# Scores of a second graph-attention layer: from an extended weight matrix, or from products of the projected tiles

### What is the reference?

```python
def _L1_gnn_ref(x, adj, W, a1, a2):
    h = jnp.einsum('bnf,hfo->bhno', x, W)
    s1 = jnp.einsum('bhno,ho->bhn', h, a1)
    s2 = jnp.einsum('bhno,ho->bhn', h, a2)
    e = jax.nn.leaky_relu(s1[..., :, None] + s2[..., None, :], negative_slope=ALPHA)
    mask = (adj > 0)[:, None, :, :]
    attn = jax.nn.softmax(jnp.where(mask, e, NEG_INF), axis=-1)
    h_prime = jnp.einsum('bhnm,bhmo->bhno', attn, h)
    B, H, N, Fo = h_prime.shape
    return jnp.transpose(h_prime, (0, 2, 1, 3)).reshape(B, N, H * Fo)
...
x = _layernorm(x + _L0_gnn_ref(x, adj, L0_gnn_W_l, L0_gnn_W_r, L0_gnn_a), axis=-1)
x = _layernorm(x + _L1_gnn_ref(x, adj, L1_gnn_W, L1_gnn_a1, L1_gnn_a2), axis=-1)
```

### What does the change do?

The 16 columns of W1 times the vectors go, with the stages that compute them, and the copy of the scores from `ps_high`. In their place GpSimd multiplies each projected tile by both vectors (`products1`, 1,024 elements in each partition), into buffers that lie where `ev` and `prod1` are, and VectorE sums over the 64 elements of each head (`sums_of_products1`) into `s_both`. The vectors are loaded, spread over the partitions, into the place of `ev2` after the last `weigh0`. The lists of all engines are new up to the first gates; behind them they are as before. In the list of GpSimd two `products1` stand between the `elu` stages of the second graph, six more ahead of the first `weigh1`, and eight between the first three pairs of `weigh1` and `split_xw`.

```diff
     "gpsimd": (
-        "leaky*8 weigh0*4 leaky*2 weigh0*3 leaky weigh0 leaky*5 weigh0*2 elu weigh0 elu weigh0 elu*2 scale0*2 weigh0*4 "
-        "elu*4 ones scale0*2 elu*4 narrow scale0*2 elu*2 narrow elu scale0 narrow elu scale0 ones narrow*5 factors weigh1 "
-        "split_xw weigh1 split_xw weigh1 split_xw weigh1 split_xw combine1*2 add1 weigh1 add1 combine1*2 split_xw weigh1 "
...
+        "leaky*8 weigh0*5 leaky weigh0 leaky weigh0 leaky*2 weigh0 leaky*4 weigh0*3 elu*4 weigh0 scale0*2 weigh0*3 elu "
+        "weigh0 elu*3 scale0*2 elu narrow elu narrow scale0 elu*2 ones scale0 narrow*4 elu*2 products1*2 elu*2 scale0*2 "
+        "products1*6 narrow*2 ones weigh1 products1*2 split_xw weigh1 products1*4 split_xw factors products1*2 weigh1 "
+        "split_xw weigh1 combine1*2 split_xw add1 combine1 weigh1 add1 combine1 split_xw add1 combine1 add1 weigh1 "
+        "combine1 split_xw add1*2 combine1 weigh1 combine1 add1 split_xw weigh1 add1 combine1*2 split_xw add1 weigh1 "
+        "combine1 split_xw add1 factors weigh1 add1 combine1*3 add1*2 split_xw weigh1 add1 combine1 scale1 combine1 "
...
-        w1 = sb("w1", [P, KC, 2 * D + 4 * H], F32R)
-        a_cols = sb("a_cols", [P, KC, 2, H], F32)
+        w1 = sb("w1", [P, KC, 2 * D], F32R)
...
+            with ExitStack() as shared:
+                prod1 = shared.enter_context(nc.sbuf_tensor("prod1", [P, 2 * D], F32))
...
+        ev_flat = [e[:, :, :, :].rearrange("p t a c -> p (t a c)") for e in ev]
+        v_bc = ev_flat[2][:, 0:2 * D].rearrange("p (v h o) -> p v h o", v=2, h=H)
+        prod = [ev_flat[0][:, 0:2 * D], ev_flat[1][:, 0:2 * D], prod1[:, :]]
...
+        def products(n):
+            return n % 2 if n < T else 1 + (n + 1) % 2
...
-                sp.wait_ge(w0_ready, KC)
-                sp.dma_start(a12, a12_rows.rearrange("v h o -> v (h o)")).then_inc(a12_loaded, 16)
+
+            def load_v(_, __):
+                sp.wait_ge(xw0_ready, B * T)
+                sp.dma_start(ev_flat[2][:, 0:2 * D], v_rows).then_inc(v_loaded, 16)
 
             def load_rows(b, k):
...
+            def products1(b, j):
+                n = b * T + j
+                if n == 0:
+                    pool.wait_ge(v_loaded, 16)
+                pool.wait_ge(y_out, B * T + n + 1)
+                if n - 1 > 0:
+                    pool.wait_ge(s_ready, n - 1)
+                if b > 0:
+                    pool.wait_ge(narrow_ready, T)
+                pool.tensor_tensor(prod[products(n)].rearrange("p (v h o) -> p v h o", v=2, h=H),
+                                   hh[b][:, j, :, 0:d].unsqueeze(1).broadcast_to([P, 2, H, d]), v_bc, ALU.mult).then_inc(prod_ready, 1)
...
-                act.activation(w1_hi[:, :, 0:D], w1_raw, ACT.Copy).then_inc(w1_hi_ready, 1)
+                act.activation(w1_hi, w1_raw, ACT.Copy).then_inc(w1_hi_ready, 1)
...
-            def turn_w1(_, q):
-                act.wait_ge(w1_turned, q + 1)
-                act.activation(w1_t[:, q, :], ps_w[q % 2], ACT.Copy).then_inc(w1_t_ready, 1)
-
-            def low_w1(_, __):
-                act.wait_ge(wa_done, KC)
-                act.activation(w1_hi[:, :, D:D + 2 * H], ps_wa, ACT.Copy).then_inc(w1_hi_ready, 1)
...
-                act.activation(s_both[b][:, j, :], ps_high[:, Q * d:], ACT.Copy).then_inc(s_ready, 1)
-                act.activation(hh[b][:, j, Q:H, 0:d], ps_high[:, 0:Q * d].rearrange("p (h o) -> p h o", h=Q), ACT.Copy
+                act.activation(hh[b][:, j, Q:H, 0:d], ps_high.rearrange("p (h o) -> p h o", h=Q), ACT.Copy
...
+                    if m < 2:
+                        act.wait_ge(s_ready, (m + 1) * T)
...
-            def turn_a(_, __):
-                dve.wait_ge(a12_turned, 1)
-                dve.wait_ge(hsel_ready, 3)
-                dve.tensor_tensor(a_cols[:, :, :, :], ps_a.unsqueeze(3).broadcast_to([P, KC, 2, H]),
-                                  hsel[:, :, :].unsqueeze(2).broadcast_to([P, KC, 2, H]), ALU.mult).then_inc(a_cols_ready, 1)
-
-            def low_w1(_, __):
-                dve.wait_ge(w1_hi_ready, 2)
-                dve.tensor_tensor(w1_lo[:, :, D:D + 2 * H], ps_wa, w1_hi[:, :, D:D + 2 * H].bitcast(F32), ALU.subtract
-                                  ).then_inc(w1_ready, 1)
+                dve.tensor_tensor(w1_lo, w1_raw, w1_hi.bitcast(F32), ALU.subtract).then_inc(w1_ready, 1)
...
+            def sums_of_products1(b, j):
+                n = b * T + j
+                dve.wait_ge(prod_ready, n + 1)
+                dve.tensor_reduce(s_both[b][:, j, :], prod[products(n)].rearrange("p (c o) -> p c o", o=d), AX.X, ALU.add
+                                  ).then_inc(s_ready, 1)
...
-            def turn_a(_, __):
-                pe.wait_ge(a12_loaded, 16)
-                for q in range(KC):
-                    mm = pe.transpose(ps_a[:, q, :], a12[:, q * P:(q + 1) * P], ident[0:2, 0:2])
-                mm.then_inc(a12_turned, 1)
-
-            def turn_w1(_, q):
-                pe.wait_ge(w1_loaded, 16 * KC)
-                if q >= 2:
-                    pe.wait_ge(w1_t_ready, q - 1)
-                for k in range(KC):
-                    mm = pe.transpose(ps_w[q % 2][:, k * P:(k + 1) * P], w1_raw[:, k, q * P:(q + 1) * P], ident[:, :])
-                mm.then_inc(w1_turned, 1)
-
-            def weigh_w1(_, k):
-                if k == 0:
-                    pe.wait_ge(w1_t_ready, KC)
-                    pe.wait_ge(a_cols_ready, 1)
-                for q in range(KC):
-                    mm = pe.matmul(ps_wa[:, k, :], w1_t[:, q, k * P:(k + 1) * P], a_cols[:, q, :, :].rearrange("p v h -> p (v h)"),
-                                   start=(q == 0), stop=(q == KC - 1))
-                mm.then_inc(wa_done, 1)
-
```

More of the change, by code:

```diff
@@ L14 @@
 CORES = 8
-INPUTS = ("xT", "x", "adjT", "W_r", "a_rows", "W_rows", "a12_rows")
+INPUTS = ("xT", "x", "adjT", "W_r", "a_rows", "W_rows", "v_rows")
 P = 128
@@ L22 @@
     "tensor": (
[15 rows of a table removed]
-    "scalar": (
-        "load_w0 split_x*2 load_w0*3 split_x leaky load_adj split_x pick split_x load_adj leaky split_x leaky split_w1 "
-        "turn_w1*2 split_x*2 load_adj leaky*2 load_adj leaky*2 split_x*2 load_adj turn_w1*2 split_x leaky load_adj*2 "
-        "split_x load_adj split_x spread_top0 load_adj weigh0 leaky split_x leaky weigh0*2 split_x low_w1 weigh0 leaky*2 "
[15 rows of a table removed]
[13 rows of a table added]
+    "scalar": (
+        "load_w0 split_x*2 load_w0*3 split_x*2 leaky*2 load_adj*2 split_x leaky split_w1 split_x*2 leaky*2 load_adj "
+        "split_x leaky load_adj split_x*2 load_adj*2 leaky*2 split_x load_adj split_x*2 spread_top0 load_adj weigh0 "
+        "leaky weigh0 load_adj leaky split_x*2 leaky weigh0 leaky weigh0 load_adj*2 split_x weigh0 leaky weigh0 leaky "
[15 rows of a table added]
         "evict1*2 divide1*2 all1 evict1*3 norm1 evict1 weigh1 all1 split_xw evict1*2 all1 evict1*2 divide1 all1 evict1*2 "
         "norm1 all1*2 evict1*2 divide1 all1 evict1*2 divide1 all1 evict1*3 all1 norm1 evict1 divide1 all1 divide1 "
[2 rows of a table removed]
[2 rows of a table added]
     "vector": (
-        "load_w0 split_x*2 load_w0*3 split_x*4 score*2 split_w1 split_x mask split_x mask score*2 split_x mask split_x "
-        "mask score turn_a score split_x mask score*2 top0 mask split_x turn_top0 split_x spread_top0 mask weigh0 mask "
[13 rows of a table removed]
-    "gpsimd": (
[9 rows of a table removed]
[18 rows of a table added]
+    "gpsimd": (
[10 rows of a table added]
     "sync": (
-        "load_w0 load_xt*2 load_w0*3 load_xt*4 load_w1 load_xt*10 load_rows*4 store_x1*4 load_rows*4 store_x1*4 "
-        "load_rows*4 load_x1*8 store_x1*4 load_rows*4 store_x1*4 load_x1*8 load_residual*4 store1*2 load_residual*2 "
-        "store1*2 load_residual*2 store1*12 "),
[4 rows of a table added]
 }
@@ L105, in streams @@
         "load_w1": [(0, 0)],
+        "load_v": [(0, 0)],
         "load_rows": tiles,
@@ L122, in streams @@
         "scale1": [(0, 0), (0, 1), (0, 2), (0, 3), (1, 0), (1, 1), (1, 2), (1, 3)],
+        "products1": tiles,
+        "sums_of_products1": tiles,
         "split_x": tiles,
@@ L126, in streams @@
         "pick": [(0, 0)],
-        "turn_w1": [(0, k) for k in range(KC)],
         "spread_top0": batches,
-        "low_w1": [(0, 0)],
         "norm0": tiles,
@@ L140, in streams @@
         "score": tiles,
-        "turn_a": [(0, 0)],
         "mask": tiles,
@@ L163, in streams @@
         "project0": [(0, 2), (0, 3), (0, 4), (0, 5), (0, 6), (0, 7), (1, 0), (1, 1), (1, 2), (1, 3), (1, 4), (1, 5), (1, 6), (1, 7)],
-        "weigh_w1": [(0, k) for k in range(KC)],
         "sum0": [(b, (g, t)) for b in range(B) for g in range(2) for t in range(T)],
@@ L170, in streams, with program @@
     }
-def program(nc, xT, x, adjT, W_r, a_rows, W_rows, a12_rows, out, x1_d):
+def program(nc, xT, x, adjT, W_r, a_rows, W_rows, v_rows, out, x1_d):
     B, N, D = x.shape
-    H, d = a12_rows.shape[1:]
+    d = a_rows.shape[1]
+    H = D // d
```

(58 more changed lines are left out.)

### What does the profiler show before the change?

The page is one execution under the profiler, slowest core; times in us unless marked ns, Lnnn a source line. Parts: engine busy times, 40 slices in busy tenths (PEclk is TensorE's granted clock), DMA queues, the critical chain, the costliest instruction groups (busy, mean ns, idle before and its releaser), DMA issues.

```text
span 385.8 us, 7918 instructions; the slowest of 8 cores (383.0 to 385.8 us)
## 1 busy us (share of the span) xinstructions
PE 370.1 (96%) x2827; PEld 356.9 (93%) x2827; DVE 301.8 (78%) x580; ACT 260.9 (68%) x737; POOL 264.1 (68%) x270
## 2 busy tenths in 40 slices
PE   6999999999999999999999999999999999999980
PEld 5888889999998998999999999999999999999980
DVE  3266678888867662338799899999999999998984
ACT  4365244076462664675667789799998987978994
POOL 2425478496925265533359899998998999989672
PEclk9999999999999999999999999999999999999997
DMA  8948857604398516321000000000000410000005
GB/s 206 275 123 224 255 147 225 186 2 136 84 229 249 179 55 181 95 62 48 0 3 2 3 0 3 0 2 3 1 2 29 143 49 27 31 29 14 16 29 190
DMA packets 16315, 34.11 MB, mean 88 GB/s; under 512 B 1938, under 2 KB 1938, under 8 KB 16276
## 3 DMA queue, kind: packets, MB, share of 16 engines
q1 hardware_dynamic: 13972, 25.21, 22.8%
q10 hardware_dynamic: 2304, 8.39, 7.6%
HBM read 25.20 MB, written 8.39 MB: 87 GB/s over the span
## 4 chain that ended last, share of the span: by engine, by line
PE 74%; DVE 11%; DMA 6%; ACT 3%; POOL 2%; issue 2%; SPq 0%; ACTq 0%; DVEq 0%; POOLq 0%
PE ps_four L1311 14%; PE ps_pair L1287 13%; PE ps_y L1311 13%; PE ps_y L1214 8%; DVE gate L1038 6%; PE ps_four L1162 4%; PE ps_four L1164 3%; PE ps_four L1163 3%; PE ps_pair L1214 3%; DMA x_res<-x_scratch 2%; ACT x_res L736 2%; DVE stats L967 2%; PE ps_four L1270 2%; DMA x_res<-x 1%; DMA hh<-xT 1%
## 5 line engine op out<-in xcount | busy, mean ns | idle before, releaser
L1038 DVE SCALAR_TENSOR_TENSOR gate<-ps_four,fac,at 128x512 fp32r<-128x512 f32 x256 | 171.9, 740 | 8.7 <-PE ps_y L1311 7.9
L1287 PE MATMUL ps_pair<-xs,at 128*128 128x260 f32 x512 | 72.3, 283 | 0.0
L1311 PE MATMUL ps_four<-xs,gate 128*128 128x260 f32 x512 | 68.4, 283 | 0.3 <-DVE gate L1038 0.3
L1311 PE MATMUL ps_y<-xs,gate 128*128 128x260 f32 x496 | 67.3, 282 | 0.0
L1287 PEld LDWEIGHTS ps_pair<-xs,at 128*128 128x128 f32 x512 | 66.8, 188 | 0.4
L1311 PEld LDWEIGHTS ps_four<-xs,gate 128*128 128x128 f32 x512 | 64.5, 188 | 0.7 <-DVE gate L1038 0.5
L1311 PEld LDWEIGHTS ps_y<-xs,gate 128*128 128x128 f32 x496 | 63.7, 188 | 0.5
L823 ACT ACTIVATE ax<-ps_pair,fac 128x130 f32<-128x130 f32 x128 | 40.6, 375 | 15.7 <-PE ps_pair L1287 15.6
L624 POOL TENSOR_TENSOR xs<-xw,xs 128x1040 fp32r<-128x1040 f32 x16 | 36.0, 2247 | 19.8 <-ACT xs L808 19.8
L641 POOL TENSOR_TENSOR ev<-ev,ax 128x520 f32<-128x520 f32 (+1 forms) x32 | 37.9, 1185 | 7.2 <-ACT ax L823 3.1
L638 POOL TENSOR_TENSOR ev<-ev 128x520 f32<-128x520 f32 (+1 forms) x32 | 35.0, 1094 | 2.6 <-ACT ev L844 2.6
(11 more groups left out here) (168 smaller groups left out, 827.6 us busy)
## 6 DMA issues: line engine op xcount, KB each, us to landing
hh<-adjT ACTq DMA_DIRECT2D x16, 512.0 KB, 4.9
x_res<-x_scratch SPq DMA_DIRECT2D x24, 256.0 KB, 4.2
hh<-xT SPq DMA_DIRECT2D x16, 256.0 KB, 4.2
x_res<-x SPq DMA_DIRECT2D x16, 256.0 KB, 5.0
x_scratch<-x_res SPq DMA_DIRECT2D x16, 256.0 KB, 2.4
out<-x_res SPq DMA_DIRECT2D x16, 256.0 KB, 2.1
x_res<-W_r SPq DMA_DIRECT2D x4, 256.0 KB, 6.0
x_res<-W_rows SPq DMA_DIRECT2D x4, 256.0 KB, 5.3
```

What stands on the lines that cost most here:

```text
L1038: ins = dve.scalar_tensor_tensor(out=gate[m % 2][:, u, :], in0=ps_b[m % 2], scalar=fac[b][:, 0, u, h:h + 1], in1=at32[:, u, half * NH:(hal ...
L1287: mm = pe.matmul(ps_ax[:, 0:4 * C], at32[:, u, c * P:(c + 1) * P], xs[:, s:s + 2, u, 2:4, :].rearrange("p s a c -> p s (a c)"), start=(u = ...
L1311: mm = pe.matmul(gated_sum(M)[:, 0:4 * C], gate[m % 2][:, u, i * P:(i + 1) * P], xs[:, (b * H + h) % Q, u, :, :].rearrange("p a c -> p (a ...
```

### How long did it take before?

| | |
|---|---|
| time, median of 3 runs | 386.18 us (386.08 to 387.15) |
| the profiled execution's own time | 387.51 us |
| its span, slowest core (all cores 383.0 to 385.8) | 385.8 us |
| busy over the span: TensorE, weight load, VectorE, ScalarE, GpSimd | 370.1, 356.9, 301.8, 260.9, 264.1 us |
| busy from 200 to 370 us, the same engines | 169.7, 168.4, 162.6, 147.8, 153.1 us |
| chain that ended last, by engine | TensorE 74%, VectorE 11%, DMA 6%, ScalarE 3%, GpSimd 2% |

### What was predicted before the run?

TensorE was taken to bound the kernel nearly everywhere: 386.2 us less 6.6 us of its work plus 2 us of its waits gave 381.6 us, range 379 to 386.

### What happened to the run time?

Faster: a run takes 0.97% less time than it did.

The kernel after took 383.19 us (median of 4 runs, 382.76 to 383.52), against 386.18 us for the kernel before (386.08 to 387.15). One more execution of the kernel before took 408.06 us; the ratios here leave such slow executions out. The ratio is 0.9903, 95% interval 0.989 to 0.9917, so about 3.7 us were saved by the ratio (0.0097 of 386.2; the interval is 3.2 to 4.2 us, and the medians differ by 3.0). Timed again on another occasion the ratio was 0.9915 (0.9886 to 0.9944).

The account below looks back on a forecast made before the run.

Parts of the forecast that it names:

- 6.6 us of work taken from TensorE: On TensorE: removed products with the vectors and turns of W1, 5.3 us, plus narrower projected tiles, 1.3 us.
- 2 us of new waits: TensorE waiting around the second batch's tiles and second head's split operand because GpSimd is nearly full: about 2 us lost.
- an estimated 5.3 us of turns and products: TensorE, ahead of the gates: products with the vectors, 3.8 us, and turning W1, 2.1 us, counted as 5.3 for overlap.
- Work taken from it ahead of the gates should move all that follows forward: TensorE before the gates: its removed work, 6.6 us together, shortens the kernel if no other engine becomes late.
- The load: GpSimd, about 120 to 180 us: 16 added products of about 2.2 us, 35 us; already busy 6.99 of 10 from 140.
- The first batch's scores: Ahead of the first weighing: expected at about the same moment as before, not 6 us earlier.
- The second head's split operand: End of the second layer's projections: expected ready close to when TensorE runs out of projections.
- The term of the columns: Second half of each projected tile, 272 to 256 columns: 289 against 282 ns over 192 matmuls, 1.3 us saved.

### Why was the prediction right in its direction, and where its steps failed?

The forecast was 381.6 us, 4.6 us less than before, as 6.6 us of work taken from TensorE less 2 us of new waits. The kernel took 383.19 us, about 3.7 us less. The main cause of the result is the work that TensorE lost during the first layer, an estimated 5.3 us of turns and products. It counted only together with the new lists. Four measurements, as ratios to the kernel before, say so:

| | with the work on W1 | without it |
|---|---|---|
| old lists, scores from the extended columns | 1 | 1.0001 (0.9981 to 1.0022) |
| new lists, products on GpSimd, narrower tile | 1.0057 (1.0037 to 1.0078) | 0.9903 (0.989 to 0.9917) |

With the work put back as matmuls on the identity the kernel took 389.69 us, and the gain was gone; from the first projection to the last sum five of its cores took 358.0 to 358.1 us (the three others were held up by a lower clock or an extra wait), against 357.7 to 359.4 before and 353.5 to 354.9 after. With the work taken out of the old kernel alone the time did not move beyond 0.2%. The lower row also holds the narrower tile and the products, so it is not the lists alone that differ between the rows; new lists without the products were not run.

**"Work taken from it ahead of the gates should move all that follows forward" was the weak step.** The prediction made it depend on nobody else becoming late, and looked for that on GpSimd alone. It held under the new lists, less 0.8 to 1.8 us of new waits of TensorE between 15 and 65 us, which I did not have in my sum. Under the old lists it failed: TensorE, busy throughout before, stood idle for 2.5 to 5.2 us of the 5.3 it had been spared. A TensorE busy for 20.00 of 20 us had hidden a second limit close behind it: splits of x stand behind masks, and masks behind adjacency loads of 512 KB in two buffers. With these loads halved (and a mask of ones) the old lists without the work gave 0.9905, and the idle time fell to 1.7 to 2.0 us. That run points to the loads; the kernel with the work in place was not run with halved loads. Two cores of the unhalved kernel were also granted half the clock after their waits, 1.6 us on one of them. The time is that of the slowest core, and from the first projection to the last sum the cores needed 355.6 to 359.5 us there, against 357.7 to 359.4 us before: the slowest gained nothing.

The Trainium skill, "DMA: Bandwidth & Descriptors", section "Issuing engines are not separate DMA queues", says that transfers started by ScalarE, SyncE or GpSimd run on the same 16 DMA engines and interleave. The traces are in line with it: on the slowest core of each the loads of x on SyncE's queue landed after 4.2 us in the median before, after 6.0 us in the kernel after, where they meet the adjacency on ScalarE's queue sooner, and under the old lists without the work after 5.1 us with the full adjacency and 3.8 us with it halved. The Trainium skill, "Perfetto Trace Analysis", section "Identifying the Most-Contended Engine", warns that matmul busy time is a bad measure of how close TensorE is to its roofline, and asks for the busy share of the weight loads. The two numbers differ here: from 40 to 60 us before, the weight loads were busy for 17.19 of 20 us while matmuls showed 20.00. So 20.00 of 20 was no proof that nothing else was close, though the 17.19 does not name the second limit either.

**The 2 us of waits of TensorE that GpSimd was to give back were wrong in their cause.** The load came as forecast, 16 products of 2,208 ns, GpSimd busy 7.0 to 9.2 of the 10 us from 140 to 150. But with products over an eighth of the elements (451 ns each) the ratio was 0.9932, no better, and TensorE's wait of 0.8 to 1.0 us ahead of the second batch's first projection stayed. TensorE was idle there before too: between the first and the last projection of the second layer for 0.5 to 1.0 us before and for 1.0 us after. The trace shows what makes the longer wait: in the new list TensorE turns two tiles right ahead of this projection, and stands until the first of them is split, by ScalarE (0.61 us) and VectorE (0.70 us). In the old list the steps of the serial maximum stood between and behind these turns. So by the trace it is the order of TensorE's list, and not GpSimd; no run changed this place of the list alone. The chain on the slowest core (start us, us, what):

```profile
145.81 0.45 PE ps_pair L1192 x4
...
146.28 0.61 ACT xT_hi L746
...
146.91 0.70 DVE xT_lo L973
...
147.66 0.38 PE ps_y L1206
```

The first batch's scores were complete between 148.4 and 152.0 us before and between 146.8 and 149.9 after, some 2 us earlier and not 6, much as I had said. The second head's split operand was ready at 174.83 us on the slowest core, near the end of the projections (175.22), where it was at 169.66 before. TensorE's first gated sum (175.06) needs only the first head's operand; the first product that needs the second one is the `all1` at 176.02. GpSimd's operand, then TensorE:

```profile
172.58 2.25 POOL L629 TENSOR_TENSOR xs<-xw,xs 128x1040 fp32r<-128x1040 f32 x1
```

```profile
175.06 1.12 PE L1279 MATMUL ps_four<-xs,gate 128*128 128x260 f32 x8
176.02 1.13 PE L1255 MATMUL ps_pair<-xs,at 128*128 128x260 f32 x8
```

The operand was ready 1.2 us ahead of its use, so it cost nothing.

**The term of the columns, forecast at 1.3 us, held.** From the first to the last projection of the second layer the kernels took 56.5 us before on five of the eight cores (57.0 to 57.6 on the others) and 54.8 to 54.9 after. Of the 1.7 us one `all1` of 1.0 us has only moved behind, and TensorE was idle 0.5 us longer (1.0 against 0.5 on these five cores), which leaves 1.2 us for the columns. That is an estimate: no run changed the columns alone.

**What was given back** is then: 0.8 to 1.8 us in the first layer's projections, up to 0.5 us around the second batch, 1.3 us in `all1`, 2.1 to 3.6 us together. That my 2 us came near it was luck: they stood for waits on GpSimd, of which the runs show none, and the waits behind loads, the list's own wait and the slower `all1` were not in my sum. So the gain was forecast at 4.6 us and measured at about 3.7.

### What carries over to other kernels?

A bottleneck engine that never waits hides how late its suppliers would be. Before counting work taken from it as time, find for each supplier what stands ahead of it in its own engine's fixed list (here a mask that waits for a load), and how long ago that was ready. Work removed and lists remade are one change: measure them crossed, with the work put back under the new order and taken out under the old. And an engine that becomes 90% busy for a while, as GpSimd did here, need not cost anything if its results still land before the bottleneck asks.

### What did the runs show of the hardware that I had not expected?

- Waits of TensorE can cost more than their length. After working for 1.7 of 4 us one core was granted the 1.2 GHz level for a stretch, in which matmuls of 512 columns started 0.43 us apart instead of 0.23; it lost 1.6 us. Another core of the same run worked for 1.4 of the same 4 us and kept 2.4 GHz. With one entry of TensorE's list moved (idle for 4.3 to 6.0 us from 15 to 65 us) seven of eight cores lost clock there: the granted clock of the 50 us was 0.97 on six of them and 0.93 on one.
- The granted clock also fell on cores whose TensorE never stood still. On one chip cores 2 and 3 were granted 0.81 to 0.82 from 22 to 37 us in the traces of three kernels with the new lists, while TensorE was busy for 15.00 of these 15 us. The kernel before, executed 17 times on that chip, had a mean granted clock of at least 0.985 on every core; with the work put back under the new lists some cores fell to 0.980 to 0.983 in each of six executions. No run here shows why.
- Matmuls of the same shape took 283, 285 or 286 ns in the mean with tensors at other places in SBUF or other lists ahead, 1.3 us over 512 of them. Putting the tensors back brought half of it back; the rest is unexplained.
